# A recommendation tower on one core: an order of its own for the last two groups

## The diff under test

The loop of slots ends at slot 127, the last one with products. Behind it each engine runs a list of its own for the last work of groups 13 to 15 (`LAST` is 15, `PREV` is 14). Rounds of groups 15 and 14 alternate between the four banks of `outer_ps` and the four of `turn_ps` and `sum_ps`. ACT takes the relu of two banks of a round, DVE that of the other two; in layer 2 both rounds are then folded, where before DVE added the second to the first and one was folded. DVE takes two spreads of these groups from GpSimd, `h1` and `h2` get two buffers, and the projection of group 15 and the first tower layer of group 13 move ahead of the sums of slot 127. The diff, cut to its core:

```diff
+LAST, PREV = GROUPS - 1, GROUPS - 2
+ROUND_AT = {PER * g + ROUNDS[k] + q: (k, g, q) for g in range(GROUPS) for k in range(2) for q in range(TURNS)
+            if PER * g + ROUNDS[k] + q < STEPS}
+END_ROUNDS = [(0, LAST, 0), (1, PREV, 0), (0, LAST, 1), (1, PREV, 1), (1, LAST, 0), (1, LAST, 1)]
+ROUND_NO = {of: n for n, of in enumerate([ROUND_AT[s] for s in sorted(ROUND_AT)] + END_ROUNDS)}
...
-        h2 = sb("h2", [P, HID2])
+        h1 = sb("h1", [P, 2, HID1])
+        h2 = sb("h2", [P, 2, HID2])
...
-            sp.wait_ge(y_ready, GROUPS)
+            sp.wait_ge(y_ready, GROUPS - 1)
...
+
+            z_spread(1, PREV)
...
-            for slot in range(LAST_SLOT + 1):
+            def z0_spread_last():
+
+                dve.wait_ge(z0_ready, GROUPS)
+                dve.wait_ge(z0_done, LAST)
+                z = z0_rows[:, LAST % 2, :].rearrange("p (q j u) -> p j q u", j=J, u=1).broadcast_to([P, J, G4, ROWS])
+                m = row_sb[:].rearrange("p (a b r) -> p a b r", a=1, b=1).broadcast_to([P, J, G4, ROWS])
+                nc.vector.tensor_tensor(z0_diag[:].rearrange("p (j q r) -> p j q r", j=J, q=G4), z, m,
+                                        ALU.mult).then_inc(diag_ready, 1)
+
...
+            def z_spread_last(k, z):
+
+                m = sample_sb[:].rearrange("p (q r a) -> p q r a", q=1, a=1)
+                nc.vector.tensor_tensor(z_wide[:, k, :, :].rearrange("p q (r a) -> p q r a", a=4),
+                                        z.rearrange("p (q u a) -> p q u a", q=G4, u=1).broadcast_to([P, G4, R, 4]),
+                                        m.broadcast_to([P, G4, R, 4]), ALU.mult).then_inc(z_wide_ready[k], 1)
+
+            def relu_half(k, g, q, src):
+
+                dve.wait_ge(outer_done, ROUND_NO[k, g, q] + 1)
+                dve.wait_ge(fold_done[k], g)
+                nc.vector.tensor_scalar(relu_k[:, k, q, 2:, :, :].rearrange("p j h n -> p j (h n)"), src, 0.0, None,
+                                        ALU.max).then_inc(end_relu_dve, 1)
...
+            def relu_hidden1_odd(g, bank):
+
...
+                for i in (1, 3):
+                    nc.vector.tensor_scalar(h1[:, g % 2, i * P:(i + 1) * P], bank[:, i // 2 * P:(i // 2 + 1) * P], b_cols[:, i:i + 1], 0.0,
+                                            ALU.add, ALU.max).then_inc(h1_ready_dve, 1)
+
+            def reduce_last(k, g, src):
...
+                dve.wait_ge(fold_done[k], g + 1)
+                nc.vector.tensor_reduce(z_cat[:, g, (k + 1) * F:(k + 2) * F], src.rearrange("p (f o) -> p o f", o=F),
+                                        AX.X, ALU.add).then_inc(z_ready[k], 1)
...
+            for slot in range(STEPS):
                 products(slot)
...
+            turn_proj(LAST)
+            finish0(LAST)
+            z0_spread_last()
+            reduce_last(0, PREV, outer_ps[:, 1, 0:F * F])
+            dve.wait_ge(z0_done, GROUPS)
+            z_spread_last(0, sum_ps[:, 1, SUM_COLS:SUM_COLS + F])
+            relu_half(0, LAST, 0, outer_ps[:, 2:, :])
+            relu_half(1, PREV, 0, sum_ps[:])
+            relu_half(0, LAST, 1, outer_ps[:, 2:, :])
+            relu_half(1, PREV, 1, sum_ps[:])
+            reduce_last(0, LAST, outer_ps[:, 0, 0:F * F])
+            dve.wait_ge(z_ready[0], GROUPS)
+            dve.wait_ge(outer_done, ROUND_NO[1, PREV, 1] + 1)
+            z_spread_last(1, z_cat[:, LAST, F:2 * F])
+            reduce_last(1, PREV, turn_ps[:, 0, 0:F * F])
+            relu_half(1, LAST, 0, outer_ps[:, 2:, :])
+            relu_half(1, LAST, 1, sum_ps[:])
+            reduce_last(1, LAST, outer_ps[:, 0, 0:F * F])
+            relu_hidden1_odd(PREV, outer_ps[:, 3, :])
+            dve.wait_ge(z_t_done, GROUPS)
+            dve.wait_ge(h1_done, LAST - 1)
+            nc.vector.tensor_copy(h0[:, LAST % 2, :], sum_ps[:, 0, 0:P]).then_inc(h0_ready, 1)
+            relu_hidden1_odd(LAST, sum_ps[:, 1, :])
+
...
+            def relu_hidden2(g, i, src):
+
...
+                at_least(act, y_done, g - 1)
+                nc.scalar.activation(h2[:, g % 2, i * P:(i + 1) * P], src, ACT.Relu,
+                                     bias=b_cols[:, H1 + i:H1 + i + 1]).then_inc(h2_ready, 1)
...
+            def relu_hidden1_even(g, bank):
+
...
+                for i in (0, 2):
+                    nc.scalar.activation(h1[:, g % 2, i * P:(i + 1) * P], bank[:, i // 2 * P:(i // 2 + 1) * P], ACT.Relu,
+                                         bias=b_cols[:, i:i + 1]).then_inc(h1_ready, 1)
+
+            def relu_half(k, g, q, src):
+
...
+                nc.scalar.activation(relu_k[:, k, q, 0:2, :, :].rearrange("p j h n -> p j (h n)"), src, ACT.Relu).then_inc(end_relu_act, 1)
...
+                if slot == STEPS - 1:
+                    relu_hidden1(LAST - 2)
...
+
+            relu_hidden2(LAST - 2, 0, sum_ps[:, 0, SIDE])
+            act.wait_ge(z_wide_ready[0], GROUPS)
+            nc.scalar.copy(z_cat[:, LAST, 0:F], sum_ps[:, 1, SUM_COLS:SUM_COLS + F]).then_inc(z0_taken, 1)
+            relu_hidden2(LAST - 2, 1, turn_ps[:, 0, 0:P])
+            relu_half(0, LAST, 0, outer_ps[:, 0:2, :])
+            relu_half(1, PREV, 0, turn_ps[:])
+            relu_half(0, LAST, 1, outer_ps[:, 0:2, :])
+            relu_half(1, PREV, 1, turn_ps[:])
+            relu_half(1, LAST, 0, outer_ps[:, 0:2, :])
+            relu_half(1, LAST, 1, turn_ps[:])
+            act.wait_ge(y_done, LAST - 1)
+            nc.scalar.copy(y_sb[:, (LAST - 2) * P:(LAST - 1) * P], outer_ps[0:1, 2, 0:P]).then_inc(y_ready, 1)
+            act.wait_ge(z_t_done, LAST)
+            nc.scalar.copy(h0[:, PREV % 2, :], outer_ps[:, 1, 0:P]).then_inc(h0_ready, 1)
+            relu_hidden1_even(PREV, outer_ps[:, 2, :])
+            relu_hidden1_even(LAST, turn_ps[:, 1, :])
+            relu_hidden2(PREV, 0, turn_ps[:, 0, 0:P])
+            relu_hidden2(PREV, 1, outer_ps[:, 1, 0:P])
+            relu_hidden2(LAST, 0, outer_ps[:, 0, 0:P])
+            relu_hidden2(LAST, 1, outer_ps[:, 2, 0:P])
+            act.wait_ge(y_done, GROUPS)
+            nc.scalar.copy(y_sb[:, PREV * P:], sum_ps[0:1, 0, 0:2 * P]).then_inc(y_ready, 1)
...
+            def end_round(k, g, q, banks):
+
+                b = bias_wide[:, k, :].rearrange("p (h n) -> p h n", h=1).broadcast_to([P, HALF_G, F * F])
+                for j in range(J):
+                    nc.tensor.matmul(banks[j], ones_sb[j * R:(j + 1) * R, :], b[j * R:(j + 1) * R, :, :], start=True, stop=False)
+                products_of_round(k, g, q, banks)
...
+            def end_fold(k, g, q, out):
+
+                for h in range(HALF_G):
+                    for j in range(J):
+                        last = nc.tensor.matmul(out[j * R:(j + 1) * R, :], fold_sb[:], relu_k[:, k, q, j, h, :],
+                                                start=q == 0 and h == 0, stop=q == TURNS - 1 and h == HALF_G - 1)
+                if q == TURNS - 1:
+                    last.then_inc(fold_done[k], 1)
+
+            def wait_end_relus(k, g, q):
...
+                n = END_ROUNDS.index((k, g, q)) + 1
+                pe.wait_ge(end_relu_act, n)
+                pe.wait_ge(end_relu_dve, n)
...
+                if slot == STEPS - 1:
+                    pe.wait_ge(outer_relu, ROUND_NO[0, PREV, 1] + 1)
+                    hidden1(LAST - 2, h1_banks)
+                    project(LAST)
                 sum_pairs(slot)
...
-                    if (g := group_at(slot, FOLD[k])) is not None:
+                    if (g := group_at(slot, FOLD[k])) is not None and (k, g) != (0, PREV):
...
+
+            outer = [outer_ps[:, j, :] for j in range(J)]
+            other = [turn_ps[:, 0, :], turn_ps[:, 1, :], sum_ps[:, 0, :], sum_ps[:, 1, :]]
+            end_fold(0, PREV, 0, outer_ps[:, 1, 0:F * F])
+            end_fold(0, PREV, 1, outer_ps[:, 1, 0:F * F])
+            pe.wait_ge(h1_ready, H1 * (LAST - 1))
+            pe.wait_ge(relu0_ready, 3 * (STEPS - 1))
+            hidden2(LAST - 2, 0, sum_ps[:, 0, SIDE])
+            pe.wait_ge(relu0_ready, 3 * STEPS)
+            pe.wait_ge(y_ready, LAST - 2)
+            pe.wait_ge(diag_ready, GROUPS)
+            nc.tensor.matmul(sum_ps[:, 1, SUM_COLS:SUM_COLS + F], z0_diag[:], own_sb[:], start=True, stop=True).then_inc(z0_done, 1)
+            hidden2(LAST - 2, 1, turn_ps[:, 0, 0:P])
+            pe.wait_ge(proj_ready, GROUPS)
+            pe.wait_ge(z_ready[0], LAST)
+            pe.wait_ge(z_wide_ready[0], GROUPS)
+            end_round(0, LAST, 0, outer)
+            pe.wait_ge(z_wide_ready[1], LAST)
+            pe.wait_ge(h2_ready, H2 * (LAST - 1))
+            pe.wait_ge(z0_taken, GROUPS)
+            end_round(1, PREV, 0, other)
+            wait_end_relus(0, LAST, 0)
+            end_round(0, LAST, 1, outer)
+            wait_end_relus(1, PREV, 0)
+            end_round(1, PREV, 1, other)
+            wait_end_relus(0, LAST, 1)
+            end_fold(0, LAST, 0, outer_ps[:, 0, 0:F * F])
+            end_fold(0, LAST, 1, outer_ps[:, 0, 0:F * F])
+            wait_end_relus(1, PREV, 1)
```

(110 more changed lines are left out.)

## What the kernel has to compute

```python
xk = x                                   # (2048, 16 fields, 256)
for i in range(3):
    z = einsum('bfe,bge->bfge', x, xk).reshape(B, F * F, E).swapaxes(1, 2)
    z = relu(einsum('bcl,oc->bol', z, Ws[i]) + bs[i][None, :, None])
    z = z.sum(-1); outs.append(z)
    xk = broadcast_to(z[:, :, None], (B, F, E))
h = concatenate(outs + [dense_ctx], axis=1)
h = relu(h @ W_top1 + b_top1)            # 64 -> 512
h = relu(h @ W_top2 + b_top2)            # 512 -> 256
y = h @ W_top3                           # 256 -> 1
```

## The kernel as it stood

| | before |
|---|---|
| median of 3 runs | 594.34 us (592.83 to 595.11) |
| profiled execution, own time | 597.39 us |
| its span | 595.6 us |
| busy: PE, DVE, ACT, POOL | 546.0, 531.4, 406.6, 462.2 us |
| last product of DVE ends (timeline) | 543.71 us |
| last copy of `y` into `y_sb` starts (timeline) | 593.51 us |

### Profiler output for the unedited kernel

How to read it: one execution, slowest core, us unless ns; L and a number is a source line. 1 busy time by engine, 2 the same in 40 slices (tenths; PEclk the granted TensorE clock), 3 DMA queues, 4 the chain that set the end, 5 groups by cost and what they waited for, 6 DMA issues and landing times.

```text
span 595.6 us, 17693 instructions
## 1 busy us (share of the span) xinstructions
PE 546.0 (92%) x7456; PEld 324.5 (54%) x7456; DVE 531.4 (89%) x236; ACT 406.6 (68%) x1218; POOL 462.2 (78%) x565
## 2 busy tenths in 40 slices
PE   1777989999999999999999999999999999998675
PEld 1333545555656565655556565655566565655343
DVE  4899899999999999999999999999999999995201
ACT  3565756858777786858777786858777786856332
POOL 5899998897979888897979888898979888861000
PEclk9999989999999999999999999999999999999877
DMA  3522222222222222222222222222222222200000
GB/s 86 142 72 72 64 72 65 63 64 64 64 64 71 59 68 65 64 63 65 63 64 72 61 66 64 63 64 67 61 69 67 64 64 66 61 28 2 1 1 1
DMA packets 16881, 35.98 MB, mean 60 GB/s; under 512 B 7969, under 2 KB 8353, under 8 KB 16801
## 3 DMA queue, kind: packets, MB, share of 16 engines
q0 software_dynamic: 12288, 33.57, 19.6%
q1 hardware_dynamic: 4514, 1.29, 0.9%
HBM read 34.84 MB, written 0.01 MB: 59 GB/s over the span
## 4 chain that ended last, share of the span: by engine, by line
DVE 33%; issue 25%; PE 18%; ACT 13%; POOL 10%; DMA 0%; DVEq 0%; ACTq 0%; SPq 0%; POOLq 0%
DVE prods L208 24%; PE sum_ps L520 8%; DVE relu_k L365 6%; POOL emb L248 5%; ACT relu_k L429 5%; PE sum_ps L544 3%; ACT relu L419 2%; PE outer_ps L573 2%; POOL prods L258 2%; PE turn_ps L500 2%; ACT emb_t L401 2%; POOL prods L208 2%; PE outer_ps L597 1%; ACT prods L409 1%; DVE z_cat L371 1%
## 5 line engine op out<-in xcount | busy, mean ns | idle before, releaser
L208 DVE TENSOR_TENSOR prods<-turn_ps,emb_t 128x3360 f32<-128x3360 f32 x128 | 462.6, 3644 | 12.0 <-ACT emb_t L402 11.1
L248 POOL DMA_INDIRECT emb<-tables,rows_sb x256 | 251.4, 982 | 44.8 <-issue 38.1
L520 PE MATMUL sum_ps<-prods,w_sb 128*32 128x272 f32 x4096 | 266.0, 397 | 10.1 <-POOL prods L208 10.1
L520 PEld LDWEIGHTS sum_ps<-prods,w_sb 128*32 128x32 f32 x4096 | 126.2, 110 | 101.9 <-POOL prods L208 12.9
L419 ACT ACTIVATE relu<-sum_ps,bias_sb 128x120 f32<-128x120 f32 x256 | 91.0, 365 | 101.9 <-PE sum_ps L520 101.7
L258 POOL TENSOR_TENSOR prods<-emb_t 128x256 f32<-128x256 f32 x128 | 95.0, 742 | 34.2 <-ACT emb_t L402 31.5
L401 ACT COPY emb_t<-turn_ps 128x512 f32<-128x512 f32 x128 | 75.4, 589 | 47.2 <-PE turn_ps L500 40.6
L500 PE MATMUL turn_ps<-ident_sb,emb 128*128 128x128 f32 x512 | 85.8, 291 | 19.0 <-DMA emb<-tables,rows_sb 9.9
L429 ACT ACTIVATE relu_k<-outer_ps 128x2048 f32<-128x2048 f32 x48 | 90.5, 1886 | 8.4 <-PE outer_ps L573 8.3
L500 PEld LDWEIGHTS turn_ps<-ident_sb,emb 128*128 128x128 f32 x512 | 54.9, 143 | 66.0 <-issue 35.4
L409 ACT ACTIVATE prods<-emb_t 128x512 f32<-128x512 f32 x128 | 83.0, 648 | 0.1
(11 more groups left out here) (42 smaller groups left out, 258.3 us busy)
## 6 DMA issues: line engine op xcount, KB each, us to landing
emb<-tables,rows_sb POOLq DMA_INDIRECT x256
w_sb<-w_top SPq DMA_DIRECT2D x1, 512.0 KB
w_sb<-w_top SPq DMA_DIRECT2D x1, 256.0 KB
ids_sb<-ids_t SPq DMA_DIRECT2D x1, 128.0 KB, 2.0
z_cat<-dense_b SPq DMA_DIRECT2D x1, 128.0 KB
ident_sb<-ident SPq DMA_DIRECT2D x1, 64.0 KB, 2.1
w_sb<-w_cols SPq DMA_DIRECT2D x1, 64.0 KB, 2.1
wp_sb<-w_proj SPq DMA_DIRECT2D x1, 32.0 KB
```

The costliest lines, as they stand in the source:

```text
L208: eng.tensor_tensor(out, every, shifted, ALU.mult).then_inc(done, 1)
L248: nc.gpsimd.indirect_dma_start(out=emb[:, k % EMB_RING, t * E:(t + 1) * E], out_offset=None, in_=tables, in_offset=bass.IndirectOffsetOnAx ...
L520: last = nc.tensor.matmul(sum_ps[s * 2 * F:(s + 1) * 2 * F, k % 2, 0:SUM_COLS], w_sb[:, c, odd, :], x[:, c, 2 * s + odd, :, :], start=c == ...
```

## Measured

New time over old: 0.969, so faster.

The changed kernel takes 575.3 us (median of 4 runs, 575.15 to 575.6) against 593.88 us before in the same comparison: 18.6 us less, a ratio of 0.969 with a 95% interval of 0.9661 to 0.9718.

What follows compares the result with a forecast made beforehand. DVE's products bound the part up to slot 127; only the 46 us tail could move, to 31 us (27 of PE, 4 exposed), with sums about 1 us later. Net about 14.5 us less: 579.8 us, range 576 to 585 us.

Steps and rivals of the forecast that it cites:

- What bounds the kernel: Up to slot 127 DVE's products set the time, ending at 543.7 us in both; only the 46 us behind the last sums can move.
- Relus hidden behind matmuls: In the tail, half a relu per engine takes about 1.1 us and hides behind the next round's matmuls.
- what is left of the tail: From the last sums to the last copy of y: 31 instead of 46 us.
- PE's own work: Matmul work in the tail, about 27 us: six rounds, four folds, six second-layer products and 4 us of small tower matmuls.
- Four microseconds of relus, reduces and hand-offs: In the tail, about 4 us of last relus, reduces and hand-offs between engines stay exposed.
- The sums: The last sums come about 1 us later, as group 15's projection and a tower layer go ahead and a fold moves behind.
- The clock: In the tail it can give a little either way; a fuller PE should keep it higher, though the tower still has gaps.

## Review

### Why the prediction had the direction right and the size too small

**The main cause.** The kernel became 18.6 us faster because the tail behind the last products is no longer a strict turn of PE and one relu. With the new list alone, so with one set of banks and each relu whole on ACT, it took 588.39 us; the second set of banks and the split relus together are worth the other 13.1 us. When unused matmuls filled PE's waits in that kernel, so that the clock stayed up, it took 583.76 us: of the 13.1 us, 4.6 are the clock and 8.5 are relus that leave PE's path. Step by step, with idle PE kept busy by these unused matmuls in every row but the first and the last, the medians go down like this:

| step | median | gain |
|---|---|---|
| before | 593.7 us | |
| order before, PE's waits filled with unused matmuls (clock kept) | 589.65 us | 4.0 |
| new list, one set of banks, whole relus, filled | 583.76 us | 5.9 |
| the same, relus split between ACT and DVE, filled | 581.03 us | 2.7 |
| the change: also two sets of banks taking turns | 575.3 us | 5.7 |

The largest part, 8.4 us, is relus that leave PE's path: 5.7 by the second set of banks and 2.7 by the split. The new list gives 5.9 and the clock 4.0. The steps of 5.9 and 5.7 join runs of different comparisons, in which the kernel before had medians of 593.7 to 594.8 us, so they are good to about 1 us. The stretch behind the last sums, at a clock of 1.00 in each of these four traces, agrees: 39.45, 33.59, 30.66 and 25.54 us, steps of 5.9, 2.9 and 5.1. The parts are not independent either: without fillers, the second set of banks with whole relus, which DVE took for the rounds of that set, was worth 10.9 us (588.39 to 577.49), and the split with one set 6.2 us (588.39 to 582.17), because each also kept the clock up, the split in part.

**What bounds the kernel.** It was said that up to the last products nothing changes and that only the 46 us behind the last sums can move. The traces bear out the tail: it measures 45.96 us before and 25.54 after, and the sums end 3.84 and 4.08 us behind DVE's last product. That product was to end at 543.7 us in both and ended at 541.97 us after; the granted clock between 80 and 100 us, 0.91 before and 1.00 after, differs between kernels with the same code there, so this is not shown to come from the change.

**Relus hidden behind matmuls.** It was said that half a relu takes about 1.1 us and hides behind the other round. ACT took 1.02 us and DVE 1.23 us, and PE is idle 1.48 us in the whole tail instead of 14.48. This step held. The Trainium skill's page "Perfetto Trace Analysis", section "Matmuls", advises that independent groups of matmuls rotate through different PSUM banks so that ACT or DVE empties one while the next is computed; the runs agree, with 5.7 us at a kept clock for the second set of banks under split relus.

**The step that failed: what is left of the tail, put at 31 us.** It is 25.5 us. Two terms were too large:

- PE's own work was put at 27 us (six rounds at 1.4, four folds at 1.93, six second-layer products at 1.1, 4 for the rest); PE is busy 24.06 us. A row's duration runs from the first start to the last, modelled end, and back to back the next group starts before that end. The 1.4 us of a round add up two rows that overlap: in the chain of the trace before (the work that ended last, followed back through its waits: start, length, engine, tile, line, count) it already took 1.32 us behind a relu.

```profile
553.03 0.40 PE outer_ps L568 x4
553.43 0.92 PE outer_ps L573 x16
```

In the chain of the changed kernel a round behind other PE work costs 1.25 us and a fold 1.73:

```profile
557.25 1.73 PE turn_ps L732 x32
558.97 0.33 PE outer_ps L694 x4
559.30 0.92 PE outer_ps L702 x16
```

By that chain the six rounds come to about 7.5 us instead of 8.4 (an estimate, six times 1.25), the four folds to 7.25 instead of 7.7 and the six second-layer products to 6.1 instead of 6.6; what is left for the rest is about 3.2 instead of 4.

- Four microseconds of relus, reduces and hand-offs were to stay bare; 1.48 us do. The list puts other work into most of them: the reduce and the spread of group 15 (557.30 to 558.45 us on DVE) run under the fold of group 14, and behind the last round the output of group 13, the features of group 14 and half a fold run while the relus do. In the chain these stand between the rows of that wait and the next layer:

```profile
561.27 0.29 issue
561.57 0.60 PE outer_ps L652 x4
562.16 0.37 PE outer_ps L638 x4
562.53 1.86 PE outer_ps L732 x32
564.40 0.67 PE outer_ps L748 x8
```

**The sums.** They were to end 1 us later, since a projection and a tower layer go ahead of them; counted from DVE's last product they end 0.24 us later. In the kernel before, a fold of 1.93 us stood right ahead of the last sums, and it moved behind them; this was named but not counted. The sum of the forecast does not close either: 46 less 31 and less 1 is 14 us, and it says 14.5; for that half microsecond no row stands.

**The clock.** It was said to give a little either way. It gave to one side: the granted clock in the tail went from 0.81 to 1.00, and with its waits filled by unused matmuls and nothing else changed the kernel before gained 4.0 us. Between 569 and 571 us of its trace the clock was 0.50, the lower of its two levels (1.2 of 2.4 GHz), and the fold that ran there took 3.64 instead of 1.93 us. The 46 us of the trace before held that loss already, and the count of PE's work was made at usual lengths, so this term was in the sum without being named; what failed was to call it open. The Trainium skill's page "TensorE: Matmul & The Clock Gate", section "A second HAM failure mode: psum-queue depth-cycling", tells of a kernel in which PE pauses shortly between groups of matmuls and loses throughput because the clock is throttled and released again; the runs here show a clock that falls and rises again: with the new list, one set of banks and whole relus, a round took 2.20 us behind a pause and 1.32 us with the pause filled, and the stretch lasted 37.93 us at 0.82 and 33.59 us at 1.00.

**Why the terms add up to more than the miss.** Behind DVE's last product the traces give 20.2 us (20.4 in the tail, less the 0.24), the medians 18.6 us. The profiled execution before, at 597.39 us and a mean clock of 0.982, is the slowest of that kernel; its other runs took 591.55 us at 0.994 to 596.71 us at 0.983. It lies 3.5 us above the median of 593.88 us, and 1.7 us of that can be the later end of DVE's last product; so its tail is longer than that of a median run by about 1.8 us (an estimate from these figures). The forecast took its 46 us from that trace and its starting time from the median, and by luck this hid a part of the error.

**Left open.** The 5.9 us of the new list were not taken apart. The early projection (1.92 us behind the last sums in the chain of the old order with its waits filled), the tower layers of earlier groups, the spreads on DVE and the second buffers of `h1` and `h2` are all in it, and so is a trade: the second rounds of layer 2 are folded by PE (32 matmuls more) instead of added by DVE, whose relu with the addition stood twice in that chain with 2.30 us.

### What to carry to other kernels

In a drain phase where PE and the engine that empties its banks take strict turns, look for banks that the main loop has left free and let two independent groups alternate; splitting each eviction between ACT and DVE comes second (2.2 us here with two sets of banks, 2.7 with one and the clock kept). When such a tail is priced, take a group's cost from the distance to the next group's start in a back-to-back stretch, not from its listed duration, and price the matmuls that stretched as a term of its own.

### What the runs showed of the hardware

- With whole relus in one set of banks, PE waited about 2 us before each of four rounds (8.2 us in all). The round ahead of the first wait took 1.25 us, the one behind it 2.20, and the granted clock of the stretch was 0.82. With eight unused bf16 matmuls in each of four waits it was 1.00, and the kernel became 4.6 us faster by work that is thrown away.
- With split relus in one set of banks PE's four waits were up to 1.4 us long, and the time varied with the mean granted clock of the run, 580.5 us at 1.000 to 584.0 us at 0.991. In the slowest of these runs the round behind the third wait took 2.33 us (0.62 and 1.71) after two of 1.30, and the stretch was at 0.90. The kernel before varied likewise, 591.55 us at 0.994 to 597.39 us at 0.982, while the changed kernel stayed within 0.45 us at 1.000.
- Not all of that is the tail: five of the eight traces lose clock between 80 and 100 us of the main loop (0.91), with the same code there as in others that do not.
